# A selective scan on one Trainium2 core: the time step is spread over the states by DMA instead of by TensorE

### What is the reference?

```python
dts = jax.nn.softplus(dts + dt_projs_b[None, :, :, None])
As = -jnp.exp(A_logs).reshape(K, DI, N)
def step(h, inp):
    u_t, d_t, B_t, C_t = inp
    dA = jnp.exp(d_t[..., None] * As)
    h = h * dA + (d_t * u_t)[..., None] * B_t[:, :, None, :]
    y = jnp.einsum('bkcn,bkn->bkc', h, C_t)
    return (h, y)
```

### What was edited?

- dt is no longer spread by TensorE. `high_dt`, `low_dt`, `dth` and `spread_dt` go. When the softplus of a direction is there, SP writes dt (96 x 1024 floats) to a DRAM buffer `dt_rows`, and each tile is loaded from it with a DMA that reads 8 rows, each 16 times over, into one of four SBUF tiles `dts` (`load_tile`): even tiles by SP's queue, odd ones by ScalarE's. The load of tile i waits for the scan of tile i - 4. ScalarE issues that of tile i + 3 behind the exponential of an even tile i, and so waits there for the scan of tile i - 1.
- ScalarE's exponential is in place in `dts`, in SBUF.
- The spread dt u goes to `s2[:, i % 2]`, two tiles ahead, behind a wait for the scan of tile i - 2. Only projections are left in `s1`, and a projection waits at its start for the copy of the one before in its half.
- `input_term(i)` now writes its product back to `s2`, in PSUM, and stands right ahead of the scan of the same tile. The scan reads `dts` and `s2`. Its wait for GpSimd is now ahead of the scan.
- The steps of the next softplus come sooner: on ScalarE at j = 1, 2, 3, on VectorE `correct` and `tail` behind j = 4, `floor` and `softplus` behind j = 5, `scaled` behind j = 6, `low_du` behind j = 8. `high_du` moves from j = 9 to 7.

```diff
+def load_tile(eng, m, b, i):
+    k, j = divmod(i, NG)
+    rows = m.dtd[k % 2, DB * ORDER[j]:DB * (ORDER[j] + 1), :].rearrange("(d o) n -> d o n", o=1)
+    eng.dma_start(m.dts[i % DTS][:], rows.broadcast_to([DB, NS, N])).then_inc(m.s["B"].dt_in[i % DTS], 16)
...
-    spread_du(0, (0, 1))
+    for i in range(2):
+        spread_du(i)
     for i in range(TILES):
         k, j = divmod(i, NG)
-        spread_dt(i)
-        pe.wait_ge(s.bt, TILES * b + i + 1)
...
+            pe.wait_ge(s.crep, back)
             project(k + 1, m.wdt, CP, f, s.dtp_ps)
-            spread_du(i + 1, (1 - f,))
-            pe.wait_ge(s.dtp_used, ahead)
-            spread_du(i + 1, (f,))
...
+        if i + 2 < TILES:
+            spread_du(i + 2)
...
+    odd_tile(1)
     for i in range(TILES):
         k, j = divmod(i, NG)
-        act.wait_ge(s.dt_ps, TILES * b + i + 1)
+        act.wait_ge(s.dt_in[i % DTS], 16 * ((TILES * b + i) // DTS + 1))
         g = NG * k + ORDER[j]
-        nc.scalar.activation(m.s2[:, i % 2, :], m.s2[:, i % 2, :], ACT.Exp,
+        nc.scalar.activation(m.dts[i % DTS][:], m.dts[i % DTS][:], ACT.Exp,
                              scale=m.arow[:, g:g + 1]).then_inc(s.da, 1)
+        if i % 2 == 0 and i + 3 < TILES:
+            odd_tile(i + 3)
...
-    input_term(0)
     for i in range(TILES):
         k, j = divmod(i, NG)
-        if i + 1 < TILES:
-            input_term(i + 1)
+        input_term(i)
+        if i >= HSS:
+            dve.wait_ge(s.hc, TILES * b + i - HSS + 1)
         dve.wait_ge(s.bt, TILES * b + i + 1)
         dve.wait_ge(s.da, TILES * b + i + 1)
-        nc.vector.tensor_tensor_scan(m.hs[i % HSS][:], m.s2[:, i % 2, :], m.hs[i % HSS][:], 0.0,
+        nc.vector.tensor_tensor_scan(m.hs[i % HSS][:], m.dts[i % DTS][:], m.s2[:, i % 2, :], 0.0,
                                      ALU.mult, ALU.add).then_inc(s.h, 1)
...
+            if j == 0:
+                sp.wait_ge(s.soft, 2 * (KD * b + k) + 1)
+                sp.dma_start(m.dtd[k % 2], m.dt[:]).then_inc(s.dt_out, 16)
+                sp.wait_ge(s.dt_out, 16 * (KD * b + k + 1))
+            if i % 2 == 0:
+                if TILES * b + i >= DTS:
+                    sp.wait_ge(s.h, TILES * b + i - DTS + 1)
+                load_tile(sp, m, b, i)
```

More of the change, by code:

```diff
@@ L43 @@
 HSS, HCS = 3, 6
+DTS = 4
 WIN = 7
@@ L190, in __init__ @@
         self.soft = sem(f"{L}_soft")
-        self.dt_hi = sem(f"{L}_dt_hi")
+        self.dt_out = sem(f"{L}_dt_out")
+        self.dt_in = [sem(f"{L}_dt_in{i}") for i in range(DTS)]
         self.du_hi = sem(f"{L}_du_hi")
-        self.dt_lo = sem(f"{L}_dt_lo")
         self.du_lo = sem(f"{L}_du_lo")
@@ L322, in allocate @@
     with ExitStack() as scan:
-        m.dth = [sb(scan, f"dth{i}", [CP, 2, N], F32R) for i in range(2)]
+        m.dts = [sb(scan, f"dts{i}", [P, N]) for i in range(DTS)]
         m.zs = sb(scan, "zs", [CP, N])
@@ L1218, in spread_dt @@
                 last = nc.tensor.matmul(m.s2[:, i % 2, f * HF:(f + 1) * HF], m.spread[:, ORDER[j], :],
[L1219 to L1229, removed]
                                         m.duh[k % 2][:, part, f * HF:(f + 1) * HF], start=part == 0, stop=part == 1)
-            last.then_inc(s.du_ps, 1)
+        last.then_inc(s.du_ps, 1)
     def fold(i, f):
@@ L1475, in input_term @@
             dve.wait_ge(s.brep, NHF * (KD * b + k + 1))
-        dve.wait_ge(s.du_ps, NHF * (TILES * b + i + 1))
+        dve.wait_ge(s.du_ps, TILES * b + i + 1)
+        nc.vector.tensor_tensor(m.s2[:, i % 2, :], m.s2[:, i % 2, :], m.brep[k % 2][:], ALU.mult).then_inc(s.bt, 1)
+    for step in (correct, tail, floor, softplus, scaled, low_du):
+        step(0)
+    for i in range(TILES):
+        k, j = divmod(i, NG)
+        input_term(i)
         if i >= HSS:
             dve.wait_ge(s.hc, TILES * b + i - HSS + 1)
-        nc.vector.tensor_tensor(m.hs[i % HSS][:], flat(m.s1[:]), m.brep[k % 2][:], ALU.mult).then_inc(s.bt, 1)
-    for step in (correct, tail, floor, softplus, scaled, low_dt, low_du):
-        step(0)
-    input_term(0)
-    for i in range(TILES):
-        k, j = divmod(i, NG)
-        if i + 1 < TILES:
-            input_term(i + 1)
         dve.wait_ge(s.bt, TILES * b + i + 1)
         dve.wait_ge(s.da, TILES * b + i + 1)
-        nc.vector.tensor_tensor_scan(m.hs[i % HSS][:], m.s2[:, i % 2, :], m.hs[i % HSS][:], 0.0,
+        nc.vector.tensor_tensor_scan(m.hs[i % HSS][:], m.dts[i % DTS][:], m.s2[:, i % 2, :], 0.0,
                                      ALU.mult, ALU.add).then_inc(s.h, 1)
+        if k + 1 < KD and j == 4:
+            correct(k + 1)
+            tail(k + 1)
         if k + 1 < KD and j == 5:
-            correct(k + 1)
+            floor(k + 1)
+            softplus(k + 1)
         if k + 1 < KD and j == 6:
-            tail(k + 1)
-        if k + 1 < KD and j == 7:
-            floor(k + 1)
+            scaled(k + 1)
         if k + 1 < KD and j == 8:
[L1499 to L1503, removed]
             low_du(k + 1)
@@ L1562, in scan_sync @@
 def scan_sync(nc, sp, m):
+    s = m.s["B"]
     begin(sp, m, "B")
```

43 lines of the change are left out of this document (17 added, 26 removed).

### What does the profiler show before the change?

How to read it: one execution, slowest core, us unless ns; L and a number is a source line. 1 busy time by engine, 2 the same in 40 slices (tenths; PEclk the granted TensorE clock), 3 DMA queues, 4 the chain that set the end, 5 groups by cost and what they waited for, 6 DMA issues and landing times. The chain is left out here.

```text
span 8143.6 us, 86925 instructions
## 1 busy us (share of the span) xinstructions
PE 6816.9 (84%) x32664; PEld 2753.3 (34%) x32664; DVE 5332.9 (65%) x5598; ACT 3280.9 (40%) x3610; POOL 1335.0 (16%) x804
## 2 busy tenths in 40 slices
PE   5999999977777777776767999999999999788877
PEld 1222222213233232332322444444444443333333
DVE  5777777758777686777866666666666664444444
ACT  2555555543223333232332444444444444333333
POOL 0111111104343343433423000000000000000001
PEclk8999999988787787877878999999999999888898
DMA  2111111110000000000000111111111110322222
GB/s 68 52 52 51 51 51 48 47 35 0 8 0 8 8 0 8 8 0 8 0 4 18 36 35 32 38 36 32 38 36 32 39 30 18 95 78 80 71 77 61
DMA packets 151437, 283.40 MB, mean 35 GB/s; under 512 B 46885, under 2 KB 52253, under 8 KB 151019
## 3 DMA queue, kind: packets, MB, share of 16 engines
q1 hardware_dynamic: 140267, 257.77, 10.8%
q0 software_dynamic: 10752, 20.08, 0.9%
HBM read 165.87 MB, written 89.79 MB: 31 GB/s over the span
## 5 line engine op out<-in xcount | busy, mean ns | idle before, releaser
L932 DVE TENSOR_REDUCE mx<-ring 128x1 f32<-128x1024 f32 (+1 forms) x1920 | 2172.0, 1139 | 901.5 <-PE ring L677 376.7
L828 ACT ACTIVATE pt<-ring 128x1024 f32<-128x1024 f32 (+1 forms) x1920 | 1868.6, 981 | 2183.4 <-PE ring L703 1060.0
L1534 POOL TENSOR_TENSOR hc<-hs,crep 128x1024 f32<-128x1024 f32 x384 | 980.1, 2552 | 1663.2 <-DVE hs L1490 1573.8
L727 PE MATMUL px<-pt,vo 128*32 128x512 f32 (+3 forms) x8064 | 1190.2, 580 | 7.6 <-ACT pt L828 7.5
L674 PE MATMUL ring<-kb,qb 96*128 96x512 bf16 x3072 | 1076.7, 392 | 117.8 <-ACT pt L828 38.8
L701 PE MATMUL ring<-qb,kb 99*128 99x512 bf16 x3072 | 1071.9, 390 | 26.8 <-DVE mx L932 13.6
L1229 PE MATMUL ring<-duh,spread 96*128 96x512 f32 x1536 | 647.8, 535 | 347.2 <-DVE hs L1479 215.4
L1490 DVE TENSOR_TENSOR_SCAN hs<-ring,hs 128x1024 f32<-128x1024 f32 x384 | 874.6, 2278 | 2.1 <-ACT ring L1377 2.1
L677 PE MATMUL ring<-hot,rq 128*128 128x512 f32 x1536 | 803.2, 582 | 0.0
L1377 ACT ACTIVATE ring<-ring,arow 128x1024 f32<-128x1024 f32 x384 | 416.0, 1083 | 955.1 <-PE ring L1218 955.1
L703 PE MATMUL ring<-rq,hot 128*128 128x512 f32 x1536 | 800.6, 581 | 0.0
(11 more groups left out here) (172 smaller groups left out, 6564.4 us busy)
## 6 DMA issues: line engine op xcount, KB each, us to landing
qk_parts<-part SPq DMA_DIRECT2D x192, 192.0 KB, 2.4
qb<-qk_parts SPq DMA_DIRECT2D x192, 96.0 KB
kb<-qk_parts SPq DMA_DIRECT2D x192, 96.0 KB
ocm<-os SPq DMA_DIRECT2D x576, 32.0 KB
rb<-reciprocals POOLq DMA_DIRECT2D x288, 64.0 KB, 2.5
qb<-qk_parts SPq DMA_DIRECT2D x192, 64.0 KB
kb<-qk_parts SPq DMA_DIRECT2D x192, 64.0 KB
qk_split<-hi SPq DMA_DIRECT2D x32, 384.0 KB, 3.5
```

The costliest lines, as they stand in the source:

```text
L727: last = nc.tensor.matmul(m.px[32 * g:32 * g + 32, h % 2, lo - f * HF:hi - f * HF], m.vo[img % 2][:, t, VW * head:VW * head + VC], pt[:, l ...
L828: nc.scalar.activation(pt, ps, ACT.Exp, scale=1.0 if L == "C" else HD ** -0.5).then_inc(s.pt, 1)
L932: nc.vector.tensor_reduce(out, ps, AX.X, ALU.max).then_inc(s.mx_used, 1)
L1534: nc.gpsimd.tensor_tensor(m.hc[i % HCS][:], m.hs[i % HSS][:], m.crep[k % 2][:], ALU.mult).then_inc(s.hc, 1)
```

### How long did it take before?

| | |
|---|---|
| median of 3 runs | 8146.06 us (8145.8 to 8158.58) |
| the profiled execution | 8145.44 us |
| its span in the trace | 8143.6 us |
| TensorE matmul busy | 6816.9 us (84%) |
| VectorE busy | 5332.9 us (65%) |
| ScalarE busy | 3280.9 us (40%) |
| GpSimd busy | 1335.0 us (16%) |
| scan L1490 | x384, 874.6 us, mean 2278 ns |
| product with B L1479 | x384, 467.4 us, mean 1217 ns, idle before it 353.9 us |
| spread of dt L1218 | x1536, 538.5 us |
| spread of dt u L1229 | x1536, 647.8 us |

### What did the forecast say?

TensorE was taken to bound the first half of directions 0 to 2, VectorE the second. Terms 6.0 + 166.2 + 42.4 + 3.9 + 10 = 228.5 us an image against 252.2, 190 us in all: 7955 us, range 7860 to 8095 us.

### Faster or slower?

The kernel now needs 1.3% less time.

The changed kernel takes 8046.04 us (median; 8033.58 to 8049.12) against 8147.17 us of the kernel before in the same runs: a ratio of 0.9869 with an interval of 0.9855 to 0.9883. It is 101 us faster; forecast were 190 us. The profiled execution has a span of 8047.3 us.

A forecast was written before the change was run, and what follows sets the result against it.

The forecast's parts named there:

- The bound of each half: Kernel before, directions 0 to 2: TensorE bounds the first half (busy 30.7 of 33.8 us), VectorE the second (32.4 of 34.3).
- VectorE's pace: Product with B and scan on VectorE: 3.31 us plus 0.18 us wait for its own product, 3.49 us a tile.
- The steps of softplus: VectorE's softplus steps at j = 4 to 8: together 14.1 us a direction, 42.4 us for three.
- The step that failed: ScalarE's queue at j = 2: 4.1 us of work before an exponential due 4.6 us later; nothing taken for it.
- such waits at j = 1 to 3: VectorE waiting for ScalarE there would show that ScalarE's queue of loads costs more than the prediction gave it.
- The term for the clock: TensorE comes into each direction at the low clock and is late: 2.5 us for each of four, 10 us an image.
- The 3.9 us of direction 2: Two tiles at j < 4 take TensorE 5.42 us, 1.9 us over VectorE's pace: 3.9 us.
- The term of about 3 us a tile: A tile's load on eight DMA engines takes about 3 us, between 1.9 and 3.9 us.
- The first rival: Transfers set the pace, eight engines at 3.9 us a tile: 11 us an image more, 8040 us; chance 0.18.
- that wait goes: VectorE's idle wait at each direction's end goes, with `low_du` at j = 8 and the spread due at j = 10.
- The second rival: TensorE stays at the low clock, direction 3 costs 60.7 us instead of 41.9: 8070 us; chance 0.12.
- The third: Rival: broadcast reads of one DRAM row are slow, deciding from 0.32 us a packet; 8330 us at 0.35; chance 0.08.

The follow-up runs named there:

- the version with both edits: The changed kernel with tile loads on 16 DMA engines and ScalarE's copies and softplus steps one tile later, behind the exponential: 7873.28 us, ratio 0.9662.

### Why was the prediction right, and where it was off?

**The sign and the range** held: 8046 us lies within 7860 to 8095. The gain was half of the forecast, and the total was nearer than its parts.

**The bound of each half** was read rightly from the earlier trace rows. VectorE hardly waits for TensorE any more (18.4 us in all), and the version with both edits runs two of its directions at the 56 us of the sum.

**VectorE's pace**, 3.49 us from the earlier trace rows, measured 3.50. The wait of the scan for its own product is real, and direction 3 paid for it. The steps of softplus, 14.1 us a direction, measured 14.5 in direction 0 (the scans around them are 7.9, 8.3, 7.7 and 4.6 us apart, each less 3.5); `scaled` takes 4.1 us there and not 3.48, since it reads u in column order.

**The step that failed** is the one on ScalarE: "The tightest place is j = 2, with 0.3 + 0.6 + 2.1 + 1.1 = 4.1 us. I take nothing for it". It added up ScalarE's own work and left out that each copy in that row waits for a projection, which on TensorE stands behind a spread that waits for scan i - 1. At that very place, j = 2 of direction 1, the copy waited 3.45 us and the scan 3.7. Before, the exponential waited for TensorE anyway (955.1 us in all) and VectorE for it only 2.1 us, so the order of copy and exponential didn't show; once its data came by DMA, the order was a new bound. VectorE's waits there were 20 us in the image shown, and the order alone gave back 143 us. The prediction had named such waits at j = 1 to 3 as a sign that the queue of loads on ScalarE costs more than nothing. They came, but not from there: without those loads the time stayed (8050.85 us).

**The term for the clock**, 10 us an image, stood in the sum for a TensorE that comes late into each direction and keeps VectorE waiting. No such wait of VectorE for TensorE appeared. TensorE was slow all the same (granted clock 0.58 to 0.80 by direction), but with the full clock at the turns the time did not move. So 10 us stood in the sum for a wrong reason, and made good part of the 20. That the total lies in the range is in part this luck.

**The 3.9 us of direction 2**, where TensorE has more to do than VectorE's pace allows, held: direction 2 is 3.8 us longer than direction 1 in the changed kernel, and still 3.6 us longer with the order mended, with TensorE busy without a gap over its first tiles. The wait reaches VectorE mostly through ScalarE's copies. So the 20 us and the 3 us of direction 3, less these 3.9 and less the 10 for the clock, are 9.1 us; the loop of that image measured 9.8 us more than the sum had for it.

**The transfers** were on eight engines, as the 8 signal packets of a load show, and the rule named in the prediction agrees. The term of about 3 us a tile was too small: 4.1 to 4.2 us measured. At the start of an image two loads at once were counted as 7 us and took 12.3 in five of eight images; all three of the first were there after 16.1 us in the image shown, 5.4 us each. In direction 3, where the sum allowed 10.6 us from the issue of a load to its exponential, loads took from 7.0 to 11.5 us to land (means by tile), and four tiles in the second half were 3.7 to 4.2 us apart. With 16 engines 63 us came back. The first rival was thus right on the pace (it had 3.9 us a tile), but the pace cost something at other places than it said: with 16 engines direction 3 gets 1.9 us shorter and not 4.9, directions 0 to 2 stay, and the first scan of an image comes 3.4 us sooner.

**What the gain is made of** the prediction did not ask. It wrote that with the earlier softplus "that wait goes", in one sentence, and gave it no term of its own. The earlier softplus alone gains 114 us, the rest of the change alone 49 us, both 101 us. So in the kernel as changed the transfers add nothing to the earlier softplus. In part they live off the same idle time, VectorE's wait for TensorE ahead of the product with B: 353.9 us before, 246.6 with the earlier softplus alone, 18.4 with the change. In part the new wait for the exponential (264.5 us) takes back what the transfers give: with the order mended, the pair is at 7903 us. How much is due to either is argued, not shown, since no run has the late softplus with the mended order.

**The second rival** (TensorE at the low clock in direction 3) did not happen: the clock was 0.80 there, the folds in the image shown took 2.25 us at most, and VectorE did not wait for TensorE. The third, slow reads of one row, did not either: a packet took 0.26 us and not the 0.32 from which it decides, and with 16 engines a load landed after 4.5 us.

**Left open**: what the low clock costs away from the turns of the directions, since raising it also added work; why the first two loads of an image end together in five images and one after the other in three; and where inside directions 0 to 2 the late softplus loses its 47 us.

### What carries over to other kernels?

When an engine gets its data from another source, look again at what stands ahead of its instructions in program order: a wait that was hidden behind the old dependence can become the bound. Try each part of a change by itself, above all the cheap reordering that comes with the large rebuild: here it carried as much as the whole. And try steps with two inputs in SBUF, which here took 3.2 to 4.1 us beside GpSimd and 1.2 to 1.9 alone, in one run at a place where GpSimd is nearly done: that gave 130 us with the transfers and 104 without.

### What did the runs show of the hardware?

A DMA from SP or ACT whose source had 8 rows, each repeated 16 times, sent 136 packets, 8 of them signals; with 16 rows repeated 8 times it was 144 with 16 signals. Closely following loads of the first kind landed 4.1 to 4.2 us apart; the median from issue to landing was 7.5 us for the first kind and 4.5 us for the second. Two loads of the first kind issued at once, one on each queue, landed together after 12.0 and 12.3 us in the image shown, and a third, behind the first on SP's queue, 3.8 us later; with all on SP's queue the first scan came 3.7 us sooner. The semaphore of such a load was updated once 1.0 us after the issue, and eight times more when the data landed (11.6 to 12.3 us after the issue for tile 0 of the image shown). A DMA issue with a repeated source took its queue 0.58 us, where plain ones took 0.30 to 0.46. ScalarE's exponential took 1.14 us from SBUF to SBUF and 1.09 us from PSUM to PSUM, both for 128 x 1024.
